# Attention over two query chunks at a time, normalised in its own stage, with row sums over groups of two and three key blocks

### What is the reference?

```python
qkv = h @ w_qkv + b_qkv                                 # h: x normalised and modulated
q, k = partial_rope(q), partial_rope(k)
scores = einsum('bqhd,bkhd->bhqk', qh, kh) / sqrt(32)
scores = scores + transpose(rel_table[_rel_bucket(n)], (2, 0, 1))[None]
attn = softmax(scores, axis=-1)
ctxv = einsum('bhqk,bkhd->bqhd', attn, vh).reshape(Bb, n, hid)
attn_out = ctxv @ w_out + b_out
x = x + g_msa[:, None, :] * attn_out
...                                                     # then an MLP on x
```

### Which lines change?

In attention two query chunks are worked on together: step t is now chunk `t // 32 * 2 + t % 2` and key block `t % 32 // 2`. Each of the four 32-partition rows of the product bank and of the sum bank then holds one chunk and head whole, and both are emptied twice a pair instead of four times. GpSimd adds the probabilities of three key blocks (of two in the last two rounds) before each sum. The sums are stored, read back over 128 partitions, inverted by VectorE, stored, and read back broadcast over 32 partitions each; GpSimd multiplies the context by them, and ScalarE and GpSimd split it into high and low parts, which go to DRAM. The projection reads those two parts and multiplies at once. The scratch tensors change with it.

```diff
-        QUADS = STEP // 4
-        QD, QQ = QB // 2, QB // 4
+        HALF = STEP // 2
+        QD = HALF // 2
+        GROUPS = (3, 3, 3, 3, 2, 2)
+        ROUNDS = len(GROUPS)
...
-        E0, A0, Q0, U0 = BANKS, RING // 2 - 1, ADDED // 2 - 1, BANKS
+        E0, A0, Q0, U0 = BANKS, RING, ADDED // 2 - 1, BANKS
...
+        def tile(t):
+            return t // HALF * 2 + t % 2, t % HALF // 2
...
-        TAKE_AT = {(c + 1) * QB + 2: c for c in range(NQC - 1)}
+        ADDERS = [t for t in range(STEP) if t % HALF // 2 not in FIRST_KT]
...
+                SUM_AT[HALF * h + 2 * ENDS[r] + 7] = (h, r)
+        half_sum = lambda h, r, j: pp[:, ((h * ROUNDS + r) * 2 + j) % ADDED, :, :]
+        INVERT_AT, SCALE_AT, UPPER_AT, LOWER_AT = 16, 24, 29, 31
...                                                     (sync engine)
+            def invert(n, h):
+                sp.wait_ge(sum_taken, n * 2 + h + 1 + START)
+                sp.dma_start(g["sums"][...], sx[0:P:HD, :]).then_inc(sx_out, 16)
+                sp.wait_ge(sx_out, n * 32 + (16 * h + 16) + START)
+                sp.dma_start(rc[:, :], g["sums"][...]).then_inc(rc_in, 16)
+            def spread(n, h):
+                sp.wait_ge(rc_done, n * 2 + h + 1 + START)
+                sp.dma_start(g["inverse"][...], rc[:, :]).then_inc(rc_out, 16)
+                sp.wait_ge(rc_out, n * 32 + (16 * h + 16) + START)
                 for i in range(4):
+                    sp.dma_start(sx[HD * i:HD * i + HD, :], g["inverse"][...].to_broadcast([HD, CH])).then_inc(ix_in, 16)
...
+                if begun:
+                    store(n - 1, 0)
+                    invert(n - 1, 1)
+                    spread(n - 1, 1)
                 if ahead:
                     sp.wait_ge(av_mm, n * DUOS + A0 + START)
                     load(n + 2, (u + 2) % SETS)
+                if begun:
+                    store(n - 1, 1)
+                invert(n, 0)
+                spread(n, 0)
...                                                     (TensorE)
-            def total(n, f):
+            def total(n, h, r):
+                if r == 0:
+                    pe.wait_ge(sum_taken, n * 2 + h + START)
+                pe.wait_ge(added, n * len(ADDERS) + (ADDS_UP_TO[HALF * h + 2 * ENDS[r] + 1] + A0) + START)
                 for i in range(4):
+                    mm = pe.matmul(sums[HD * i:HD * i + HD, :], ones[:, :], half_sum(h, r, i // 2)[:, i % 2, :],
+                                   start=r == 0, stop=r == ROUNDS - 1)
...                                                     (ScalarE: cx and sx taken twice a pair, and)
+            def upper(n, h):
+                act.wait_ge(cx_out, n * 128 + 64 * h + START)
+                act.wait_ge(scaled, n * 2 + h + 1 + START)
+                act.activation(cx_hi[:, :], cx[:, h, :], ACT.Copy).then_inc(cx_hi_done, 1)
...                                                     (VectorE)
+            def invert(n, h):
+                dve.wait_ge(rc_in, n * 32 + (16 * h + 16) + START)
+                dve.reciprocal(rc[:, :], rc[:, :]).then_inc(rc_done, 1)
...                                                     (GpSimd)
+            def scale(n, h):
+                pool.tensor_tensor(cx[:, h, :], cx[:, h, :], sx[:, :], ALU.mult).then_inc(scaled, 1)
+            def lower(n, h):
+                pool.tensor_tensor(cx_lo[:, :], cx[:, h, :], f32(cx_hi[:, :]), ALU.subtract).then_inc(cx_lo_done, 1)
...
-                for d in range(DUOS):
-                    pool.tensor_tensor(pp[:, d % ADDED, :, :], pe_ring[:, 2 * d % RING, :, :],
-                                       pe_ring[:, (2 * d + 1) % RING, :, :], ALU.add).then_inc(added, 1)
+                for t in range(STEP):
+                    h, j, kt = t // HALF, t % 2, t % HALF // 2
+                    r = ROUND_OF[kt]
+                    if kt != FIRST_KT[r]:
+                        out, last = half_sum(h, r, j), pe_ring[:, t % RING, :, :]
+                        if kt == FIRST_KT[r] + 1:
+                            other = pe_ring[:, (t - 2) % RING, :, :]
+                        else:
+                            other = out
+                        pool.wait_ge(exp_done, n * (2 * STEP) + (2 * t + 2 + E0) + START)
+                        pool.tensor_tensor(out, other, last, ALU.add).then_inc(added, 1)
...                                                     (project_context)
-                for part, dst in zip(g["ctx_t"], (c, c_odd)):
+                for part, dst in ((g["ctx_hi"], c_hi), (g["ctx_lo"], c_lo)):
...
-                pe.wait_ge(c_lo_done, n + 1 + START)
+                pe.wait_ge(c_in[s], n // 2 * 32 + 32 + START)
...
-                dve.tensor_tensor(c[:, s, :, :], c[:, s, :, :], c_odd[:, s, :, :], ALU.add).then_inc(c_sum_done, 1)
-                dve.tensor_tensor(c[:, s, :, :], c[:, s, :, :], inv[:, s, :, :], ALU.mult).then_inc(c_done, 1)
...
-                pool.tensor_tensor(c_lo[:, s, :, :], c[:, s, :, :], f32(c_hi[:, s, :, :]), ALU.subtract).then_inc(c_lo_done, 1)
```

More of the change, by code:

```diff
@@ L990, in attention @@
         DUOS = STEP // 2
-        QUADS = STEP // 4
-        QD, QQ = QB // 2, QB // 4
+        HALF = STEP // 2
+        QD = HALF // 2
+        GROUPS = (3, 3, 3, 3, 2, 2)
+        ROUNDS = len(GROUPS)
+        ENDS = [sum(GROUPS[:r + 1]) - 1 for r in range(ROUNDS)]
+        ROUND_OF = [r for r in range(ROUNDS) for i in range(GROUPS[r])]
+        FIRST_KT = [ENDS[r] + 1 - GROUPS[r] for r in range(ROUNDS)]
         ADDED = 4
@@ L1033, in attention @@
         sum_taken = sem("sum_taken")
-        cx_out = [sem(f"cx_out{i}") for i in range(2)]
-        sx_out = [sem(f"sx_out{i}") for i in range(2)]
-        E0, A0, Q0, U0 = BANKS, RING // 2 - 1, ADDED // 2 - 1, BANKS
+        sx_out = sem("sx_out")
+        rc_in = sem("rc_in")
+        rc_done = sem("rc_done")
+        rc_out = sem("rc_out")
+        ix_in = sem("ix_in")
+        scaled = sem("scaled")
+        cx_hi_done = sem("cx_hi_done")
+        cx_lo_done = sem("cx_lo_done")
+        cx_out = sem("cx_out")
+        E0, A0, Q0, U0 = BANKS, RING, ADDED // 2 - 1, BANKS
         held = sem("held4")
@@ L1079, in bank @@
             return ps[:, (before + i) % BANKS, :]
-        TAKE_AT = {(c + 1) * QB + 2: c for c in range(NQC - 1)}
+        ADDERS = [t for t in range(STEP) if t % HALF // 2 not in FIRST_KT]
+        ADDS_UP_TO = [sum(1 for x in ADDERS if x <= t) for t in range(STEP)]
+        TAKEN_BY = [ADDS_UP_TO[t if t in ADDERS else t + 2] for t in range(STEP)]
+        SUM_AT = {}
+        for h in range(2):
+            for r in range(ROUNDS):
+                SUM_AT[HALF * h + 2 * ENDS[r] + 7] = (h, r)
+        half_sum = lambda h, r, j: pp[:, ((h * ROUNDS + r) * 2 + j) % ADDED, :, :]
+        INVERT_AT, SCALE_AT, UPPER_AT, LOWER_AT = 16, 24, 29, 31
         @block.sync
@@ new lines, in store @@
+            def store(n, h):
+                sp.wait_ge(cx_lo_done, n * 2 + h + 1 + START)
+                for part, src in ((g["ctx_hi"], cx_hi), (g["ctx_lo"], cx_lo)):
+                    for j in range(2):
+                        qc = 2 * h + j
+                        sp.dma_start(part[bass.ds(n // PB, 1), bass.ds((n % PB) * (2 * HD), 2 * HD), qc * CH:(qc + 1) * CH]
+                                     .rearrange("o p s -> p (o s)"), f32(src[2 * HD * j:2 * HD * (j + 1), :])).then_inc(cx_out, 16)
@@ L1121, in pair @@
                     load(n + 2, (u + 2) % SETS)
[L1122 to L1125, removed]
+                if begun:
+                    store(n - 1, 1)
+                invert(n, 0)
+                spread(n, 0)
+                if not last:
+                    maxima(n + 1, (u + 1) % SETS)
             sp.dma_start(here[AUG:MROW, :], g["here"]).then_inc(here_in, 16)
@@ L1130, in _ @@
             maxima(0, 0)
+            pair(0, 0, True, False)
             with sp.Fori(0, LOOPS) as i:
-                for u in range(SETS):
-                    pair(i * SETS + u, u, True, False)
-            for n in range(LOOPS * SETS, PAIRS):
+                for j in range(SETS):
+                    pair(i * SETS + (j + 1), (j + 1) % SETS, True, False)
+            for n in range(LOOPS * SETS + 1, PAIRS):
                 pair(n, n % SETS, n + 2 < PAIRS, n == PAIRS - 1)
[L1136 to L1139, removed]
+            store(PAIRS - 1, 0)
+            invert(PAIRS - 1, 1)
+            spread(PAIRS - 1, 1)
+            store(PAIRS - 1, 1)
+            sp.wait_ge(cx_out, 128 * PAIRS + START)
         @block.tensor
@@ L1203, in pair @@
                         product(n, u, (t - 3) // 2)
[L1204 to L1207, removed]
+                    if t + STEP in SUM_AT and begun:
+                        total(n - 1, *SUM_AT[t + STEP])
+                    if t in SUM_AT:
+                        total(n, *SUM_AT[t])
             pe.sem_inc(sum_mm, Q0)
@@ L1225, in _, with take_products, take_sums @@
             product(PAIRS - 1, (PAIRS - 1) % SETS, DUOS - 1)
-            total(PAIRS - 1, QUADS - 1)
```

(130 more changed lines are left out.)

76 lines of the change are left out of this document (28 added, 48 removed).

### Where does the old version spend its time?

The page is one execution under the profiler, slowest core; times in us unless marked ns, Lnnn a source line. Parts: engine busy times, 40 slices in busy tenths (PEclk is TensorE's granted clock), DMA queues, the critical chain, the costliest instruction groups (busy, mean ns, idle before and its releaser), DMA issues. The chain is left out here.

```text
span 3938.0 us, 61391 instructions
## 1 busy us (share of the span) xinstructions
PE 3610.3 (92%) x17724; PEld 2260.9 (57%) x17724; DVE 2339.6 (59%) x4632; ACT 1501.8 (38%) x2626; POOL 1981.5 (50%) x977
## 2 busy tenths in 40 slices
PE   6799998699699999999999999999995769999998
PEld 3677776477444444444444444444432558888887
DVE  3354646344498888888888888888843832222222
ACT  2111111222016666666666666666673112111111
POOL 1344443343116666666666666666674723333333
PEclk7899999799869999999999999999997889999999
DMA  6432231445630222220222221122005920000000
GB/s 239 136 101 90 77 115 54 150 176 208 176 66 12 61 60 64 61 62 18 55 63 61 61 64 35 37 62 60 12 12 187 293 104 33 32 32 32 32 32 33
DMA packets 178954, 320.80 MB, mean 81 GB/s; under 512 B 53795, under 2 KB 70339, under 8 KB 168775
## 3 DMA queue, kind: packets, MB, share of 16 engines
q1 hardware_dynamic: 170437, 311.39, 27.4%
q10 hardware_dynamic: 8256, 6.29, 0.7%
HBM read 219.44 MB, written 103.95 MB: 82 GB/s over the span
## 5 line engine op out<-in xcount | busy, mean ns | idle before, releaser
L1348 POOL TENSOR_TENSOR probs<-probs 128x1024 f32<-128x1024 f32 x512 | 1220.7, 2386 | 737.7 <-ACT probs L1251 737.4
L1251 ACT ACTIVATE probs<-ps 128x512 f32<-128x512 f32 x2048 | 1102.0, 601 | 676.8 <-PE ps L1162 449.6
L1289 DVE TENSOR_REDUCE mx<-ps 128x1 f32<-128x512 f32 x1344 | 872.0, 684 | 135.0 <-PE ps L1157 133.6
L1157 PE MATMUL ps<-k,q 126*128 126x512 f32 x2048 | 802.4, 427 | 40.9 <-DMA v<-v_d 32.4
L1162 PE MATMUL ps<-q,k 128*128 128x512 f32 x2048 | 801.3, 425 | 9.3 <-issue 6.4
L1162 PEld LDWEIGHTS ps<-q,k 128*128 128x128 f32 x2048 | 372.2, 189 | 519.2 <-DVE mx L1289 202.9
L1172 PE MATMUL ps<-probs,v 128*32 128x512 f32 x4096 | 546.9, 606 | 26.3 <-ACT cx L1233 24.2
L1284 DVE CUSTOM_DVE_ANT_0 trash<-ps,wide 128x512 f32<-128x512 f32 x704 | 472.1, 685 | 70.3 <-PE ps L1157 63.2
L1157 PEld LDWEIGHTS ps<-k,q 126*128 126x128 f32 x2048 | 398.4, 196 | 183.7 <-DVE mx L1284 39.7
L1856 POOL TENSOR_TENSOR u_lo<-u,u_hi 128x512 fp32r<-128x512 f32 x128 | 175.9, 1376 | 447.3 <-DVE u_hi L1806 447.3
L1310 DVE TENSOR_TENSOR ps<-ps,wt 128x256 f32<-128x256 f32 (+2 forms) x704 | 276.6, 438 | 177.6 <-PE ps L1162 177.5
(11 more groups left out here) (213 smaller groups left out, 4816.7 us busy)
## 6 DMA issues: line engine op xcount, KB each, us to landing
rb<-ratio_d SPq DMA_DIRECT2D x128, 128.0 KB, 5.3
q<-q_hi_d SPq DMA_DIRECT2D x32, 512.0 KB, 8.4
k<-k_hi_d SPq DMA_DIRECT2D x32, 512.0 KB, 11.0
ctx_t_d<-cx SPq DMA_DIRECT2D x128, 128.0 KB, 2.3
x<-x_d SPq DMA_DIRECT2D x16, 1024.0 KB, 5.7
xk<-in_x_t SPq DMA_DIRECT2D x8, 1024.0 KB, 11.9
xt<-in_x_chunks SPq DMA_DIRECT2D x8, 1024.0 KB, 7.6
y<-in_x_tiles SPq DMA_DIRECT2D x8, 1024.0 KB, 5.3
```

What stands on the lines that cost most here:

```text
L1157: pe.matmul(out, q[0:MROW, u, a, qt * P:(qt + 1) * P], k[0:MROW, u, a, kc * CH:(kc + 1) * CH], start=True, stop=True).then_inc(unit_mm, 1)
L1251: act.activation(pe_ring[:, t % RING, a, :], bank(n, u, at["score", t, a]), ACT.Exp).then_inc(exp_done, 1)
L1289: dve.tensor_reduce(out, scores, AX.X, ALU.max).then_inc(unit_max, 1)
L1348: pool.tensor_tensor(pp[:, d % ADDED, :, :], pe_ring[:, 2 * d % RING, :, :], pe_ring[:, (2 * d + 1) % RING, :, :], ALU.add).then_inc(added, 1)
```

### What were the times without the change?

| what | before |
|---|---|
| time, median of 3 | 3941.0 us (3940.73 to 3942.49) |
| profiled execution, its time and its span | 3939.82 us, 3938.0 us |
| PE, DVE, ACT, POOL busy over the span | 92%, 59%, 38%, 50% |
| attention, 1300 to 1500 us: PE, DVE, ACT, POOL busy | 197.41, 167.48, 125.16, 131.44 us of 200 |
| projection, 3060 to 3120 us: PE busy, DMA share, rate | 38.23 us of 60, 0.99, 298 GB/s |
| mean granted TensorE clock | 0.955 |

### What did the forecast say?

It took TensorE's instruction stream to set attention's period, VectorE close behind. Savings 38 + 11 - 8 + 45 - 15 = 71 us gave 3870 us, 8 times in 10 between 3815 and 3915.

### Did it help?

Run time stayed within half a per cent, up by 0.18%.

| | before | after |
|---|---|---|
| time, median | 3942.3 us (3938.1 to 3947.1, 19 runs) | 3949.8 us (3941.0 to 3955.3, 19 runs) |
| after over before | | 1.0018 (95%: 1.0011 to 1.0025) |
| profiled execution: time, span | 3939.8, 3938.0 us | 3955.3, 3953.5 us |
| POOL busy over the span | 50% | 58% |

A forecast was written before the change was run, and what follows sets the result against it.

The forecast's parts named there:

- the 8 us for collisions: Attention: GpSimd's bursts of four additions, 9.5 us in six tiles of some 10.4 us, were charged 8 us.
- Fewer sum groups: Attention, TensorE: row sums go from 16 groups of four matmuls to 12 a pair; 58 us, counted as 38 saved.
- two thirds: Attention: share of the 58 us from fewer sum groups counted as saved, 38 us, because VectorE's work stays.
- The period given with it, 114.6 us: Attention's steady stretch: one head pair per 114.6 us, set by TensorE's instruction stream with VectorE close behind.
- Emptying the accumulator twice: Attention: accumulator emptied twice a pair instead of four times; its wait, 8.3 us in six pairs, halves, saving 11 us.
- Projection and tail: Output projection loses its per-chunk add, divide, split chain, saving 45 us; attention's end gives 15 us back.
- The 61.7 us: Output projection: part of TensorE's 78 us of waiting, spent behind the low part that closes the per-chunk chain.
- the 15 us of the new end: End of attention: last half must be summed, stored, inverted, spread and scaled before the stage ends; 15 us lost.
- The rival that was named: Attention: GpSimd at 90% delays sums and probabilities, 6 us a pair; projection gains nothing; about 3980 us. Slower by over 0.2%: 0.10.

### Why was the prediction wrong?

**What decided it.** The kernel was slower because two operations of VectorE on tiles of 128x32, the cast and the subtraction that split a pair's row maxima, had to wait for GpSimd's additions. They took 1.77 and 2.28 us in place of 0.18 and 0.19, in fifteen of the sixteen pairs. With these two moved to GpSimd and nothing else altered the kernel took 3884.6 us, 65 us less and 1.5% under the kernel before; the same move in the kernel before brought 9 us. So the wait cost some 56 us, and with it gone the change gains 58 to 61 us where 71 were forecast, though not by the terms that were added up, as the paragraphs below say.

**Where the argument failed.** The step that failed is the 8 us for collisions. The forecast said that GpSimd would go from 76 to 100 us of work a pair, would still fit, and that bursts of four additions would cost 8 us in all by collisions. It looked only at who waits for GpSimd's results (sums and the ring of probabilities). It didn't ask what else runs on VectorE from SBUF while GpSimd is at work; in place of 8 us that cost 56. In the kernel before, the split (the two operations) fell into GpSimd's idle time, which was 238 us of 686 and is 117 after. It was luck that it did: in eleven pairs the cast began 0.05 us behind the end of an addition. The one sign in the trace before was that in the last three pairs it met an addition's end and took 0.34 to 0.43 us in place of 0.18. Where the additions fall decided, not how many there are: with 32 a pair again, as before, but in the new order, the two still took 0.64 and 2.30 us; and in the kernel before with 40 a pair, the two intervals behind a subtraction that met no running addition were as short as with 32 (115.5 and 115.4 us), those behind one that waited 117.1 or more. And the wait was not slack of VectorE: VectorE stood for four microseconds; TensorE had banks for some two of them, was then dry for 2.8, and ran on at half its clock. The mean granted clock from 1300 to 1700 us fell from 1.00 to 0.97.

**Fewer sum groups, forecast 38 us.** Right in kind, and the size came out by luck. With the split on GpSimd in both, groups of three and two took 3884.6 us and groups of two 3921.0 us: 36 us (40 by the ratios). An ordinary pair gained 4.2 us (116.9 to 112.7), more than the four groups at 0.9 us, though the forecast counted only two thirds of them; over fifteen pairs that is 47 us, less 14 us lost in the last pair. The two thirds stood for VectorE close behind TensorE, read from its waiting for TensorE some 75 us of 686. That reading left out the bias additions, which waited for TensorE too, so it is 116 us:

```profile
L1310 DVE TENSOR_TENSOR ps<-ps,wt 128x384 f32<-128x384 f32 (+2 forms) x252 | 99.4, 438 | 44.6 <-PE ps L1162 44.6
```

The period given with it, 114.6 us, doesn't follow either: 686 us over 188/32 pairs is 116.8.

**The last pair, left out.** It has no units for TensorE and VectorE, and so GpSimd, with 113 of 117 us busy, sets its length: 117.4 us after, 100.3 before, 101.5 with additions over two blocks again and the split on GpSimd, 110.3 in the kernel before with nothing added but eight additions a pair. The 17 us were in the forecast with no term at all.

**Emptying the accumulator twice, forecast 11 us.** The wait did vanish (8.3 us in six pairs became under 0.5), but the time didn't come with it. With groups of two in both and the split on GpSimd in both, the order by two chunks and its normalisation made an ordinary pair 2.0 us longer, not 0.7 shorter. The forecast put the new order at nothing, without a reason. How it costs is open; ScalarE waits for the bias additions almost twice as long in it (155 us for 83 in 686).

**Projection and tail, forecast 45 gained and 15 lost.** The projection, from its first product on, gained 26 us, and the way from the last sum to that product, where the new normalisation lies, became 7 us shorter, not longer: the old start of the projection (read the sums, invert, store, broadcast) had been a longer chain (41.3 us) than the new end of attention (34.4). The 61.7 us that TensorE waited behind the low part held 40.2 us of that start, a single wait ahead of the first product, so only 21.5 were paid between chunks for the chain that the forecast saw in them; and no gain at that start was set against the 15 us of the new end. The net of 33 us is near the forecast 30 because these two errors cancel.

**The rival that was named** (GpSimd at 90% delays sums and ring, 6 us a pair) had the right engine and the wrong road: ScalarE waited for GpSimd's additions only once, for 3.0 us, in 686 us.

**The steps in a row,** by the ratios to the kernel before: the split moved to GpSimd in the old kernel, 9 us less; then the new order, normalisation and projection, 12 less; then sums over three blocks, 40 less; then the split back on VectorE, 68 more. Together that is the 7 us by which the kernel got slower.

### What carries over to other kernels?

When a change gives GpSimd more work, list VectorE's operations that read two SBUF inputs or copy within SBUF, however small, and see in the timeline whether they fall under GpSimd's, or come so close behind one that a shift would put them there. A row whose longest time is far above its median (0.18 and 0.43 us here, in the kernel before) is a sign. Here it helped to run them on GpSimd itself, between its additions; another place in VectorE's stream wasn't tried. A stage that runs near one engine's limit should also be read at its ends: the last turn, which lacks the other engines' work, can be bound by an engine that was never the limit.

### What did the runs show of the hardware?

Two of VectorE's operations, issued while a GpSimd addition ran, didn't run slower but stood until it ended (the record of each that waited ends 0.04 to 0.05 us behind it), and the profile books the wait as busy time of the waiting operation (2.28 us for 128x32), not as idle time. The additions aren't longer for it (2388 ns after, 2385 before). The two are the cast and the subtraction, both from SBUF to SBUF. It didn't hit the transpose (0.21 us under an addition at 2205.64), the reciprocal of 128x16 (0.24 to 0.25 us in all 32, 31 of them under an addition, one at 2190.63 us under a burst from 2189.69 to 2199.09), the reductions from PSUM (683 and 684 ns), or the bias additions with one input in PSUM and one in SBUF (437 and 438 ns). This agrees with the Trainium skill, page "SBUF — State Buffer", section "Who interferes with whom": VectorE's second pair of ports is GpSimd's only one, held for a whole instruction, and contended for by copies and casts in their two-port modes and by a tensor_tensor with two SBUF inputs. The same section says that the first to issue has it; the cast that began 0.03 us ahead of an addition, and took 0.18 us, agrees.

TensorE's granted clock was at its higher level (2.4 GHz) in attention before, from its first transpose on, but for two short stretches (mean 1.00). After the change it fell to the lower one (0.50, 1.2 GHz) within or right behind the dry spell of 2.7 to 3.0 us in fourteen of the fifteen pairs that had one, and was back some 3 to 7 us later. Shorter dry spells went either way: with additions over two blocks and the split on VectorE one of 1.7 to 2.0 us came in each of fifteen pairs, and the clock fell behind it in seven.
